# Four value folds of the preparation placed with the units that fill the first pair's row scores

### What is the reference?

```python
q = xq @ Wq + bq;  k, v = split(xkv @ Wkv + bkv)          # per head, xq and xkv are layer norms modulated by cond
x = x + softmax(q k^T / 4) v @ Wp + bp
nx = layer_norm(x) * ln_gamma + ln_beta
weights  = softmax((nx @ Wq2) (ctx @ Wk2)^T / 16)
evidence = weights @ (ctx @ Wv2)
combined = concat(nx, evidence, cond)
router   = softmax(combined @ router_W + router_b)
h        = silu(combined @ e_w1 + e_b1)                    # three experts, 512 wide
routed   = sum_e router_e * (h_e @ e_w2_e + e_b2_e)
g        = sigmoid(silu(combined @ gate_w1 + gate_b1) @ gate_w2 + gate_b2)
out      = x + g * (routed @ out_w + out_b)
```

### What was edited?

`FIRST_UNITS` falls from 15 to 11, so the value folds of the second row half (units 11 to 14) leave `FIRST` and become the first of the units that fill places; they use the two banks of those units. Five places in place of three take two units, and the places `("l2", 2)` and `("l2", 3)` take one each too. By that, units 11 and 12 stand at `("hid", 0)`, 13 and 14 at `("hid", 1)`, the six "t2" at `("hid", 2)` to `("hid", 4)`, "ab" at 5 to 8, "w2" from `("hid", 9)` to `("l2", 0)`, and "be" at `("l2", 1)` to `("l2", 3)`. Before, "t2" stood at `("hid", 0)` to 2, "ab" at 3 to 6, "w2" at 7 to 12, "be" from 13 to `("l2", 1)`. The first row scores wait for the evictions of `FIRST_UNITS` units. All else of the program is the same.

```diff
-        FIRST_UNITS = len(units)
+        FIRST_UNITS = len(units) - KD * NV // 2
...
-            take = 2 if place in (("hid", 0), ("hid", 1), ("hid", 2)) else 1
+            take = 2 if place in [("hid", m) for m in range(5)] else 1
...
-                 ("ue", 7), "g", ("un", 9), "g_hi", "g_lo", ("ue", 8), ("un", 10), ("ue", 9), ("load", 0, 1), ("un", 11), ("ue", 10),
-                 ("split", 2), ("un", 12), ("ue", 11), ("un", 13), ("ue", 12), ("split", 3), ("un", 14), ("ue", 13), ("ue", 14),
-                 "bias_rep"]
+                 ("ue", 7), "g", ("un", 9), "g_hi", "g_lo", ("ue", 8), ("un", 10), ("ue", 9), ("load", 0, 1), ("ue", 10), ("split", 2), ("split", 3), "bias_rep"]
...
-            add(("l2", 2), ("base", 2), at=-1)
+            hidden_unit(("l2", 2), ("base", 2))
...
-            add(("out", 2), ("l2", 3), at=-1)
+            hidden_unit(("out", 2), ("l2", 3))
```

### What does the profiler show before the change?

How to read it: one execution, slowest core, us unless ns; L and a number is a source line. 1 busy time by engine, 2 the same in 40 slices (tenths; PEclk the granted TensorE clock), 3 DMA queues, 4 the chain that set the end, 5 groups by cost and what they waited for, 6 DMA issues and landing times.

```text
span 1463.6 us, 28889 instructions
## 1 busy us (share of the span) xinstructions
PE 1382.0 (94%) x10618; PEld 965.9 (66%) x10618; DVE 1073.7 (73%) x2276; ACT 820.2 (56%) x1659; POOL 471.7 (32%) x501
## 2 busy tenths in 40 slices
PE   3896999999999999999999999999999999998997
PEld 3564677675867667676766767676676758675665
DVE  3676777786877778786877868687777868776754
ACT  2264756557374655748465564837565573744542
POOL 4110424243242414324242423414252332423132
PEclk9998999999999999999999999999999999999998
DMA  9212011020201101020201102020110202010000
GB/s 283 54 55 61 5 33 39 14 57 8 63 7 34 40 21 49 11 63 5 50 24 29 40 14 61 6 54 19 34 37 15 59 8 55 15 34 19 2 16 15
DMA packets 67517, 55.05 MB, mean 38 GB/s; under 512 B 27216, under 2 KB 63888, under 8 KB 67376
## 3 DMA queue, kind: packets, MB, share of 16 engines
q1 hardware_dynamic: 50800, 35.76, 9.9%
q10 hardware_dynamic: 15360, 13.25, 3.2%
q0 software_dynamic: 1216, 4.20, 0.9%
HBM read 23.84 MB, written 8.62 MB: 22 GB/s over the span
## 4 chain that ended last, share of the span: by engine, by line
PE 60%; DVE 19%; issue 9%; ACT 7%; POOL 2%; DMA 2%; ACTq 1%; SPq 0%; DVEq 0%; POOLq 0%
PE H L1137 23%; PE S L1137 17%; PE O L1137 6%; DVE h L1102 5%; PE DN L1137 3%; PE M L1137 3%; ACT probs L737 3%; DVE mx L984 3%; DVE acc L1118 3%; PE S L1275 2%; DVE xn L1043 2%; POOL hs L595 1%; ACT h L798 1%; DMA bv_bc<-in_L_xcond_bkv 1%; DVE xn L1000 1%
## 5 line engine op out<-in xcount | busy, mean ns | idle before, releaser
L595 POOL TENSOR_TENSOR hs<-h,hs 128x512 f16<-128x512 f32 x224 | 259.5, 1158 | 372.9 <-ACT hs L804 371.6
L1137 PE MATMUL H<-nx,w_n 128*128 128x512 f16 x1344 | 328.4, 380 | 7.2 <-DVE h L1102 7.2
L1137 PEld LDWEIGHTS H<-nx,w_n 128*128 128x128 f16 x1344 | 125.6, 98 | 132.2 <-DVE h L1102 17.1
L1102 DVE SCALAR_TENSOR_TENSOR h<-h,H 128x512 f32<-128x512 f32 x224 | 152.1, 679 | 76.2 <-ACT h L798 76.2
L804 ACT ACTIVATE hs<-h 128x512 f16<-128x512 f32 x224 | 140.7, 628 | 107.8 <-DVE h L1102 106.3
L984 DVE TENSOR_REDUCE mx<-S 128x4 f32<-128x480 f32 x256 | 155.4, 648 | 57.6 <-PE S L1275 57.5
L1137 PE MATMUL H<-wt,vw 121*128 121x256 f16 x1344 | 183.7, 272 | 0.0
L1137 PEld LDWEIGHTS H<-wt,vw 121*128 121x128 f16 x1344 | 130.8, 97 | 64.2
L1137 PE MATMUL S<-w_ev,ct 128*120 128x512 f16 (+1 forms) x768 | 161.3, 356 | 3.9 <-DVE vw L1023 0.5
L737 ACT ACTIVATE probs<-S 120x512 f32<-120x512 f32 x256 | 143.5, 594 | 32.4 <-PE S L1297 32.3
L757 ACT ACTIVATE vw<-S 120x512 f16<-120x512 f32 (+1 forms) x128 | 69.8, 545 | 159.5 <-PE S L1137 158.3
(11 more groups left out here) (211 smaller groups left out, 2166.1 us busy)
## 6 DMA issues: line engine op xcount, KB each, us to landing
qst<-feat SPq DMA_DIRECT2D x192, 64.0 KB, 2.0
xin<-in_x ACTq DMA_DIRECT2D x16, 512.0 KB, 4.4
out<-x1k SPq DMA_DIRECT2D x16, 512.0 KB, 2.9
kst<-kvx SPq DMA_DIRECT2D x384, 15.0 KB, 1.8
cin<-in_ctx ACTq DMA_DIRECT2D x16, 240.0 KB, 4.8
hs<-in_L_xcond_e_w POOLq DMA_DIRECT2D x4, 512.0 KB, 8.7
qst<-mth SPq DMA_DIRECT2D x16, 128.0 KB, 3.0
probs<-in_L_xcond_e_w SPq DMA_DIRECT2D x3, 512.0 KB, 12.2
```

What stands on the lines that cost most here:

```text
L595: nc.gpsimd.tensor_tensor(hs[:, 1, m, :], h32[:, m % 2, :], hs[:, 0, m, :], ALU.subtract).then_inc(g_hl, 1)
L1102: nc.vector.scalar_tensor_tensor(h32[:, m % 2, :], h32[:, m % 2, :], 1.0, HB[m % 2][:, :], ALU.add, ALU.mult)\
L1137: mm = nc.tensor.matmul(bank, lhsT, rhs, start=first and n == 0, stop=last and n == len(pairs) - 1)
```

### What were the times without the change?

| | |
|---|---|
| time, median of 3 | 1467.01 us (1466.23 to 1467.84) |
| profiled execution, its own time / span | 1465.43 us / 1463.6 us |
| granted TensorE clock, mean | 0.99 |
| busy: PE, DVE, ACT, POOL | 94%, 73%, 56%, 32% |
| chain: PE, DVE, issue, ACT | 60%, 19%, 9%, 7% |

### What did the forecast say?

Bounds: the query-stacking transfer, then short steps passed between TensorE, VectorE and ScalarE. No gain, costs 0.4 + 0.86 + 0.4 + 1.0 + 0.5 = 3.2 us, so 1470.2 us, range 1467.6 to 1474.0.

### Did it help?

Run time went up by 0.54%.

| | before | after |
|---|---|---|
| time, median (us) | 1467.01 (1465.22 to 1467.84) | 1474.27 (1473.81 to 1475.57) |
| ratio to before | | 1.0054, 95% interval 1.0042 to 1.0066 |
| span traced / own time of that execution | 1463.6 / 1465.43 | 1473.6 / 1475.38 |
| mean granted TensorE clock | 0.990 | 0.980 |

The changed kernel is 7.3 us slower by the medians; the forecast was 3.2. The two traces lie 10.0 us apart, because the traced execution of before is near the low end of its kernel's times and that of after near the high end of its own.

What follows compares the result with a forecast made beforehand.

Steps and rivals of the forecast that it cites:

- The folds stay in the shadow of the transfer: Ahead of the first row scores: the four folds stay hidden behind the query-stacking transfer, so no gain there.
- Score slots: Between row scores: two more slots hold transposes and the slow clocked product is replaced, costing about 0.4 us in sum.
- Weight products in the place of bias products: On the chain near 106 us a 1.73 us product replaces one of 0.87, 0.86 more; near 116 perhaps 0.4.
- The last bias unit ahead of the router product: Behind the softmax weights' transposes: its 0.87 us product and its addition come before the low half, about 1.0 us.
- The later load: Hidden weights' load moves from 104.00 to about 118 us; first split waits perhaps 0.5, second pair's stacking starts as much later.
- The way to end not slower: Moved units fall into idle time of their engines, only the slots' 0.4 us remains, 1467.4 us; same given chance 0.40.

### Why was the prediction wrong in size?

The direction was right and the sum was not: 3.2 us forecast, 7.3 measured, 0.3 us above the range.

**Main cause.** The change is slower because it pushes every later unit of the preparation back by four units, out of a wait that was free. The largest part is at the front: four units that transpose expert weights leave the wait for the query transfer and stand between row scores. With those four alone put back, and all later units still late, the kernel took 1470.7 us against 1474.3. The stage of the row scores shows 1.9 us of these 3.5 in the two traces; the rest lies in later stages, and its cause stays open. The second part is at the end of the turn: the kernel before with the three bias units alone at the last places took 1468.2, 1.9 us more by the ratio (0.6 to 3.4) than before. A third, smaller part is one weight product in a bias product's place, 0.8 us in the traces.

Step by step:

- **The folds stay in the shadow of the transfer: right.** With the folds at their new places and four transposing units beside them ahead of the scores, the time was that of before (ratio 0.9999, interval 0.9990 to 1.0009).
- **Score slots, 0.4 us forecast: the term that failed most.** From the first row scores to the transposed maxima took 23.62 us against 21.20, 2.4 more. The forecast let the transposes take the place of the one condition product that ran at half clock and gave that product back at full clock. In fact no condition product left the slots: two slots with transposes came in, 3.44 and 3.42 us, and two with one weight product each went out, 2.15 us each, which makes 2.6. The half clock stayed with the slots. Before, TensorE was at 0.50 until 73.6 us and the clock came back within the first condition product; after, it stayed at 0.50 through three slots of transposes of 3.1 to 3.4 us and came back at about 80.5, again within the first condition product, which still took 2.65 us (2.98 before; 1.90 for the next one in both). So that product kept most of its surcharge. Without the extra transposes the same two slots took 1.37 and 2.20 us.
- **Weight products in the place of bias products, 0.86 and 0.4 us forecast: right.** The stretch from the transposed maxima to the first evidence keys grew by 0.78 us, and the next one, up to the second transposes, by 0.28.
- **The last bias unit ahead of the router product, 1.0 us forecast: too small.** The stage from the weights' transposes to the router product took 4.90 us against 2.47. The forecast took the product at 0.87 us and started it right behind the transposes. In the trace it waited first for the addition of an earlier bias unit, which stood behind two splits, 1.83 us together, in VectorE's order, and then took 2.07 us at half clock. At full clock, with unread products in TensorE's waits, the stage still took 4.49 us. In the old order it took 2.61 with the same unread products, and that at half clock. So most of this term is order, not clock.
- **The later load, 0.5 us forecast: no more than that.** Its issue went from 104.0 to 121.6 us. ScalarE waited 0.44 us for it at its first split, and TensorE's stage around it grew by 0.15 us, which is within the spread of this stage (14.31 and 13.48 us with every unit behind the row scores in the old place). The stacking of the second pair moved by 16 us and was in time all the same.
- **A term that was missing: the clock of the next pair's first hidden chunks.** They ran at half clock until 155.6 us, and the stage to the next row scores took 6.67 us against 4.31. Only part of it is the change's: with the old order behind the row scores another trace had 5.90. Unread products that keep TensorE busy in this stretch took 3.5 us off the changed kernel and 2.0 off the kernel before; about 1.5 us is the estimate for the change, and it is not resolved.
- **The way to end not slower**, in which the units fall into idle time of their engines, didn't come about: the engines had such time, but not at those places of their orders (TensorE still waited 3.3 us for VectorE ahead of the second pair's key fold).

The Trainium skill, page "TensorE: Matmul & The Clock Gate", section "Loop structure matters more than you think", says that a long transfer wait between products leaves TensorE running at the slow clock. The trace agrees: the clock was 0.50, 1.2 GHz, at the end of the 6.8 us wait and after it.

### What carries over to other kernels?

Work that stands ahead of a transfer's landing is free only as long as it stands there: before moving units by one place, list what leaves the wait and what every later unit then lands next to, engine by engine. Price a moved unit at the clock of its new place, and don't credit it with the surcharge of the unit that it displaces: here the half clock lasted through whatever came next. Ask too which units really leave a stretch: here it was not the slow product, but two weight products at its end. Where a unit's bank waits for an eviction, its price includes all that stands ahead of the eviction in the other engine's order.

### What did the runs show of the hardware?

In the changed kernel the granted clock stayed at 0.50 through all the slots of transposes and scores, from before the first row scores at 68.0 us to about 80.5, and in both kernels it returned in the middle of the first condition product, wherever that stood. With the four transposing units put back and two slots left without units it returned at about 78.9 us, at the end of that product. Thirty unread products of 512 columns in the waits of one turn gave the kernel before 2.0 us (0.7 to 3.4), with nothing else changed.
